# The last three chunks of an outer-product matmul run bank by bank, with the last bank's columns in two parts

### What does this kernel compute?

```python
def _L0_rec_ref(x0, x, W, b):              # x0, x: (2048, 128); W: (256, 128, 128); b: (256,)
    outer = x0[:, :, None] * x[:, None, :]
    out = jnp.einsum('bfp,ofp->bo', outer, W) + b
    return out[:, :, None]
```

### What was edited?

The last three chunks run together, part by part: for one part of PSUM all nine matmuls (three chunks, three products) run one after another, then the next part. There are nine parts: seven whole banks of 512 columns, and the last bank of the second half in two parts of 256 columns, of which the first stands sixth in the order and the second last. TensorE waits for the last chunk's `zl` ahead of all nine parts, and ahead of the last part it also waits for VectorE's copy of the sixth, which lies in the same bank. ScalarE copies and stores the parts 0, 2, 4, 6, 8, VectorE copies the parts 1, 3, 5, 7, and SyncE's queue stores those.

```diff
@@ -52,6 +52,8 @@
 SPLIT_SECOND = SECOND_PIECE - 3
 WARM_UP = 16
+LAST_CHUNKS = 3
 def steps_done(g, j):
...
@@ -121,9 +123,15 @@
             return slice(n * NB, (n + 1) * NB)
-        banks = [(h, n) for n in range(BLOCKS) for h in range(HALVES)]
-        act_banks = range(0, len(banks), 2)
-        dve_banks = range(1, len(banks), 2)
+        MIDDLE = BATCH - NB // 2
+        parts = [(0, 0, NB), (1, 0, NB), (0, NB, 2 * NB), (1, NB, 2 * NB), (0, 2 * NB, 3 * NB),
+                 (1, 3 * NB, MIDDLE), (1, 2 * NB, 3 * NB), (0, 3 * NB, BATCH), (1, MIDDLE, BATCH)]
+        act_parts = range(0, len(parts), 2)
+        dve_parts = range(1, len(parts), 2)
+        EARLY_PART = 5
         def load_unit(queue, to, quarters, halves, u):
...
@@ -182,11 +190,11 @@
             load_group(GROUPS - 1)
-            for copied, i in enumerate(dve_banks):
-                h, n = banks[i]
-                sync.wait_ge(dve_bank_copied, copied + 1)
-                sync.dma_start(out_t[h, :, cols(n)], out_sb[:, h, cols(n)]).then_inc(out_stored, DMA)
-            sync.wait_ge(out_stored, DMA * len(banks))
+            for copied, i in enumerate(dve_parts):
+                h, first, last = parts[i]
+                sync.wait_ge(dve_part_copied, copied + 1)
+                sync.dma_start(out_t[h, :, first:last], out_sb[:, h, first:last]).then_inc(out_stored, DMA)
+            sync.wait_ge(out_stored, DMA * len(parts))
         @block.scalar
         def _(act):
...
@@ -247,14 +255,14 @@
             act.wait_ge(bias_loaded, DMA)
-            for copied, i in enumerate(act_banks):
-                h, n = banks[i]
-                act.wait_ge(bank_done, i + 1)
-                nc.scalar.activation(out_sb[:, h, cols(n)], acc[:, h, cols(n)], ACT.Identity,
-                                     bias=bias[:, h:h + 1]).then_inc(act_bank_copied, 1)
-                act.wait_ge(act_bank_copied, copied + 1)
-                act.dma_start(out_t[h, :, cols(n)], out_sb[:, h, cols(n)]).then_inc(out_stored, DMA)
+            for copied, i in enumerate(act_parts):
+                h, first, last = parts[i]
+                act.wait_ge(part_done, i + 1)
+                nc.scalar.activation(out_sb[:, h, first:last], acc[:, h, first:last], ACT.Identity,
+                                     bias=bias[:, h:h + 1]).then_inc(act_part_copied, 1)
+                act.wait_ge(act_part_copied, copied + 1)
+                act.dma_start(out_t[h, :, first:last], out_sb[:, h, first:last]).then_inc(out_stored, DMA)
         @block.vector
         def _(dve):
...
@@ -351,11 +359,11 @@
                     next_wl(GROUPS - 1, j)
             dve.wait_ge(bias_loaded, DMA)
-            for i in dve_banks:
-                h, n = banks[i]
-                dve.wait_ge(bank_done, i + 1)
-                nc.vector.tensor_scalar(out_sb[:, h, cols(n)], acc[:, h, cols(n)], bias[:, h:h + 1], None,
-                                        ALU.add).then_inc(dve_bank_copied, 1)
+            for i in dve_parts:
+                h, first, last = parts[i]
+                dve.wait_ge(part_done, i + 1)
+                nc.vector.tensor_scalar(out_sb[:, h, first:last], acc[:, h, first:last], bias[:, h:h + 1], None,
+                                        ALU.add).then_inc(dve_part_copied, 1)
         @block.tensor
         def _(pe):
...
@@ -439,14 +447,25 @@
                     chunk(g, j)
                 for j in range(CHUNKS):
                     chunk(g + 1, j)
-            for j in range(CHUNKS - 1):
+            for j in range(CHUNKS - LAST_CHUNKS):
                 chunk(GROUPS - 1, j)
+            def last_product(w, zz, j, part, stop=False):
+                h, first, last = part
+                wj = w[:, j // PIECE, j % PIECE, h * P:(h + 1) * P]
+                return nc.tensor.matmul(acc[:, h, first:last], wj, zz[:, j % RING, first:last], start=False,
+                                        stop=stop, skip_group_check=first == MIDDLE)
             pe.wait_ge(zl_ready, steps_done(GROUPS - 1, CHUNKS - 1))
-            for h, n in banks:
-                product(wh, zh, CHUNKS - 1, h, n)
-                product(wl, zh, CHUNKS - 1, h, n)
-                product(wh, zl, CHUNKS - 1, h, n, stop=True).then_inc(bank_done, 1)
+            for i, part in enumerate(parts):
+                if i == len(parts) - 1:
+                    pe.wait_ge(dve_part_copied, list(dve_parts).index(EARLY_PART) + 1)
+                for j in range(CHUNKS - LAST_CHUNKS, CHUNKS):
+                    last_product(wh, zh, j, part)
+                    last_product(wl, zh, j, part)
+                    done = last_product(wh, zl, j, part, stop=(j == CHUNKS - 1))
+                done.then_inc(part_done, 1)
 def kernel(r_x0, r_x, L0_rec_W, L0_rec_b):
```

More of the change, by code:

```diff
@@ L111, in build @@
     chunk_multiplied = nc.alloc_semaphore("chunk_multiplied")
-    bank_done = nc.alloc_semaphore("bank_done")
-    act_bank_copied = nc.alloc_semaphore("act_bank_copied")
-    dve_bank_copied = nc.alloc_semaphore("dve_bank_copied")
+    part_done = nc.alloc_semaphore("part_done")
+    act_part_copied = nc.alloc_semaphore("act_part_copied")
+    dve_part_copied = nc.alloc_semaphore("dve_part_copied")
     out_stored = nc.alloc_semaphore("out_stored")
```

### What did one profiled run look like?

The page is one execution under the profiler, slowest core; times in us unless marked ns, Lnnn a source line. Parts: engine busy times, 40 slices in busy tenths (PEclk is TensorE's granted clock), DMA queues, the critical chain, the costliest instruction groups (busy, mean ns, idle before and its releaser), DMA issues.

```text
span 710.5 us, 7749 instructions
## 1 busy us (share of the span) xinstructions
PE 703.0 (99%) x3088; PEld 578.3 (81%) x3088; DVE 612.5 (86%) x319; ACT 281.9 (40%) x179; POOL 0.2 (0%) x4
## 2 busy tenths in 40 slices
PE   8999999999999999999999999999999999999997
PEld 5788888888888888888888888888888888888885
DVE  7999999889888888888888889888888988888851
ACT  4454444433443343334334433443344334334421
POOL 0000000000000000000000000000000000000000
PEclk9999999999999999999999999999999999999999
DMA  9920202011020200202012010020101202000003
GB/s 348 362 90 30 89 13 77 30 50 68 30 84 4 89 30 30 89 0 89 30 30 89 17 71 30 30 89 30 59 30 35 83 30 69 20 30 0 1 1 118
DMA packets 11528, 44.16 MB, mean 62 GB/s; under 512 B 1408, under 2 KB 1408, under 8 KB 9600
## 3 DMA queue, kind: packets, MB, share of 16 engines
q1 hardware_dynamic: 10656, 42.47, 17.1%
q10 hardware_dynamic: 864, 1.57, 0.7%
HBM read 41.94 MB, written 2.10 MB: 62 GB/s over the span
## 4 chain that ended last, share of the span: by engine, by line
PE 97%; DVE 2%; DMA 1%; ACT 0%; issue 0%; SPq 0%
PE acc L365 97%; DVE z L284 1%; DVE zl L293 1%; DMA w_raw<-w_first 1%; ACT zh L231 0%; DVE wl L299 0%; DVE x_rot L357 0%; ACT wh L195 0%; SPq L133 0%
## 5 line engine op out<-in xcount | busy, mean ns | idle before, releaser
L204 ACT CAST zh<-z 128x2048 fp32r<-128x2048 f32 x120 | 229.9, 1916 | 382.6 <-PE acc L365 355.1
L275 DVE TENSOR_TENSOR zl<-z,zh 128x2048 fp32r<-128x2048 f32 x120 | 274.8, 2290 | 73.5 <-ACT zh L204 73.4
L365 PE MATMUL acc<-zh,wh 128*128 128x512 f32 x1024 | 275.9, 390 | 1.4 <-ACT zh L231 1.4
L365 PE MATMUL acc<-zh,wl 128*128 128x512 f32 x1024 | 275.4, 389 | 0.0
L267 DVE TENSOR_TENSOR z<-x_rot 128x2048 f32<-128x2048 f32 x120 | 274.2, 2285 | 0.0
L365 PE MATMUL acc<-zl,wh 128*128 128x512 f32 x1024 | 255.8, 389 | 0.0
L365 PEld LDWEIGHTS acc<-zh,wh 128*128 128x128 f32 x1024 | 191.9, 188 | 42.4 <-ACT zh L231 2.6
L365 PEld LDWEIGHTS acc<-zh,wl 128*128 128x128 f32 x1024 | 192.3, 188 | 40.1
L365 PEld LDWEIGHTS acc<-zl,wh 128*128 128x128 f32 x1024 | 192.2, 188 | 40.0
L299 DVE TENSOR_TENSOR wl<-w_raw,wh 128x1024 fp32r<-128x1024 f32 (+2 forms) x34 | 39.3, 1156 | 0.9 <-ACT wh L195 0.9
L195 ACT CAST wh<-w_raw 128x1024 fp32r<-128x1024 f32 (+2 forms) x34 | 33.9, 997 | 2.6 <-DMA w_raw<-w_first 2.6
(11 more groups left out here) (2 smaller groups left out, 0.2 us busy)
## 6 DMA issues: line engine op xcount, KB each, us to landing
w_raw<-w_pieces SPq DMA_DIRECT2D x31, 512.0 KB, 3.3
x_rot<-x_rows SPq DMA_DIRECT2D x15, 1024.0 KB, 4.8
x_rot<-x_halves SPq DMA_DIRECT2D x13, 512.0 KB, 12.5
x_rot<-x_quarters SPq DMA_DIRECT2D x9, 256.0 KB, 5.4
out_t<-x_rot ACTq DMA_DIRECT2D x4, 256.0 KB, 3.4
out_t<-x_rot SPq DMA_DIRECT2D x4, 256.0 KB, 3.6
x_rot<-x_quarters ACTq DMA_DIRECT2D x1, 256.0 KB, 3.2
w_raw<-w_first SPq DMA_DIRECT2D x1, 256.0 KB, 4.3
```

Of the source, the lines that this page charges most:

```text
L204: nc.scalar.copy(zh[:, j % RING, :], z[:, j % RING, :]).then_inc(zh_ready, 1)
L275: nc.vector.tensor_tensor(zl[:, j % RING, :], z[:, j % RING, :], zh[:, j % RING, :].bitcast(f32), ALU.subtract).then_inc(zl_ready, 1)
L365: return nc.tensor.matmul(acc[:, h, cols(n)], wj, zz[:, j % RING, cols(n)], start=start, stop=stop)
```

### What were the times without the change?

| | |
|---|---|
| time, median of 3 runs (lowest, highest) | 712.41 us (712.39, 712.51) |
| the profiled execution: time, span | 712.56 us, 710.5 us |
| TensorE matmuls: busy, instructions | 703.0 us (99%), 3088 |
| TensorE weight loads: busy | 578.3 us (81%) |
| VectorE busy | 612.5 us (86%) |
| ScalarE busy | 281.9 us (40%) |
| granted TensorE clock, mean | 0.999 |
| chain that ended last, share by engine | PE 97%, DVE 2%, DMA 1% |

### What was expected?

TensorE was taken to bound the kernel up to its last matmul, then a 4.95 us tail. Tail 1.55 us shorter, short matmuls +0.12, sum -1.4, with contention -1.3: 711.1 us, range 710.6 to 712.5.

### What happened to the run time?

Change in run time: -0.27%.

| | before | changed |
|---|---|---|
| time, median (lowest, highest), 8 runs each | 712.46 us (712.26, 712.78) | 710.50 us (710.27, 710.97) |
| ratio, 95% interval | | 0.9973 (0.9964 to 0.9981) |
| the profiled execution: time, span | 712.56, 710.5 us | 710.97, 708.9 us |

The account below looks back on a forecast made before the run.

Parts of the forecast that it names:

- the last chunk's low part (`zl`): Before the 72 matmuls of three chunks: needed at about 689.0, written at 688.07, so TensorE shouldn't wait.
- The eighteen matmuls of 256 columns: Last bank's matmuls on TensorE: 0.12 us each, 2.16 us where nine full ones were 2.04, so 0.12 us more.
- The feared case: Short matmuls on TensorE cost 0.227 us like full ones, weight load not hidden: 2.04 us more, 712.9 us; slower overall 0.07.
- The copy of the last part: Tail, ScalarE copying 256 columns: about 0.48 us, an estimate, instead of 0.75.
- the store's term: Tail: last store 3.6 us before; with the queues nearly empty and half the bytes (worth 0.36 us), about 2.3 us.
- issue and end: Tail, beside the last copy and the store's landing: the old tail's 0.6 us stay in the new one.
- contention with the store just ahead: Last store in the tail: a little contention turns the sum of -1.4 us into -1.3 us.
- The forecast gain of 1.3 us in all: Whole kernel: tail 1.55 us shorter, short matmuls 0.12 us more, a little contention; 711.1 us.
- the foot of the range: Low end of the forecast for the whole kernel's time: 710.6 us, of 710.6 to 712.5.

### Why was the prediction right in its mechanism and too small in its size?

The main cause: in the kernel before, the last store was held up by the other stores. Its 256 KB took 3.8 us to land; with the seven stores ahead of it left out they took 2.5 us, and the time fell from 712.45 to 711.31 us with the matmuls and copies as they were. Alone, that store has its packets on the DMA engines for 0.84 us (all 144 between 707.09 and 707.93), and in the kernel before a store left every 0.68 us; seven times 0.16 is 1.1 us, an estimate of what piled up, and the time to landing grew by 1.2 us from the first store (2.6) to the last (3.8). The changed kernel leaves about 2 us between most stores and 0.8 ahead of the last, so none lands later than 2.6 us, and it halves the last one, which lands in 2.0 us.

All runs side by side. The tail is from the start of the last copy to the end of the span; "chunks" says how many chunks run together at the end, part by part, and "nine parts" means that the last bank is cut in two:

| kernel | time us | tail us | last store landed in us |
|---|---|---|---|
| before | 712.46 | 4.95 | 3.8 |
| changed (three chunks, nine parts) | 710.50 | 2.89 | 2.0 |
| three chunks, whole banks | 711.24 | 3.65 | 2.5 |
| one chunk, nine parts | 712.84 | 5.1 | 4.2 |
| two chunks, nine parts | 710.90 | 3.3 | 2.4 |
| changed, last part by VectorE and SyncE's queue | 710.74 | 2.87 | 2.0 |
| before, only the last store | 711.31 | 3.69 | 2.5 |
| one chunk, nine parts, only the last store | 710.69 | 2.82 | 2.0 |

Point by point:

- TensorE was forecast not to wait for the last chunk's low part (`zl`) when three chunks run together. Right: it was written 0.95 us ahead.
- The eighteen matmuls of 256 columns were forecast at 0.12 us each, 0.12 us in all over nine full ones. Right: they start 0.12 us apart, and the matmuls of the last three chunks took 0.13 us longer than before. The feared case, that a weight load of 0.19 us sets the pace of short matmuls, didn't come: the load's recorded time lies over two of them. The Trainium skill's page "TensorE: Matmul & The Clock Gate", section "Back-to-back issue gap", gives 262 cycles for an isolated matmul of 256 columns at 2.4 GHz, an estimate of 109 ns; the trace, with a weight load for each and a granted clock of 1.00, has 120.
- The copy of the last part was forecast at 0.48 us instead of 0.75. Right: 0.47.
- The step that failed is the size of the store's term. The prediction set the last store of before at 3.6 us, between the median and the longest, and that of the changed kernel at 2.3 us, the fastest store of before (2.6 us) less the bytes saved at 350 GB/s. The gain from it was to be 1.3 us. Measured it is 3.8 - 2.0 = 1.8 us: the last store of before landed as late as any of its eight, and half the bytes landed 0.5 us sooner than a whole bank's 2.5, not 0.36 sooner than 2.6. So 0.5 us were missing: 0.3 in the new store, and 0.2 in the old one, which the prediction had put into issue and end (0.6 us, measured 0.4) and so kept in the new tail. Another 0.1 us was taken off for contention with the store just ahead, of which nothing is seen at its distance of 0.8 us: the same store alone took 2.0 us too, while 0.44 us behind a whole bank's it took 2.4. The forecast gain of 1.3 us in all, with 0.5 and 0.1 added, is 1.9, and 1.96 was measured. That put 710.50 us just below the foot of the range, 710.6.

The sum as it came out: copy -0.28, queueing of the last store 3.8 - 2.5 = -1.3, half its bytes 2.5 - 2.0 = -0.5, short matmuls +0.13, together -1.95 us.

The two halves of the change don't add up; each needs to be seen with the other. Spacing alone (three chunks, whole banks) gave -1.23 us. The small last part alone (one chunk, nine parts) gave nothing, 712.84 us with a ratio of 1.0006 (0.9997 to 1.0015), though its last copy was as short as in the changed kernel: a smaller store behind stores that still move ends no sooner. On top of the spacing the same split gave 711.24 - 710.50 = 0.74 us, with the 0.13 us of its short matmuls already paid.

The Trainium skill's page "DMA: Bandwidth & Descriptors", section "Anatomy of one DMA — SWDGE (gpsimd) path", gives a fit for one transfer of the GpSimd path, about 2.0 us fixed and the bytes at 436 GB/s; for these stores that would be estimates of 2.3 us for 128 KB and 2.6 us for 256 KB. They measured 2.0 and 2.5 on the queues of ScalarE and SyncE, and 3.8 for 256 KB with stores 0.68 us apart: the measurement decides, and the largest term here is the other stores.

What stays open is a part of the 0.5 us between the landings of 256 and 128 KB. With each store alone, in the two kernels that keep only the last, the packets of 256 KB lie between 707.09 and 707.93, those of 128 KB between 707.24 and 707.77:

```profile
DMA packets 144, 0.26 MB, mean 312 GB/s; under 512 B 16, under 2 KB 16, under 8 KB 144
...
DMA packets 144, 0.13 MB, mean 247 GB/s; under 512 B 16, under 2 KB 144, under 8 KB 144
```

That explains about 0.3 us (0.84 and 0.53). The other 0.2 us lie behind the last packet: the larger store was issued at 706.25 and landed 2.5 us later, about 0.8 us after its last packet, the smaller was issued at 706.38 and landed 2.0 us later, about 0.6 after it. Why, the traces don't tell. For one chunk in nine parts they tell only in part why its last store lands later than that of the kernel before (4.2 and 3.8 us): its last two stores leave 0.2 us apart (706.0 and 706.20) where before it was 0.74 (705.59 and 706.33), and its packets take 7.36 us of all DMA engines for the same bytes, where before it is 7.1.

### What carries over to other kernels?

Where an engine works to the last microsecond, look at the store that lands last and ask for its own time to landing, not the median of its group; then compare it with that of a store that has the queues to itself. If the two differ, results have to become final further apart than a store moves its bytes (here 0.68 us were too little for 0.84 us of packets, and 1.36 were enough). Reordering the last pieces of work costs nothing where the same work is done in another order and its inputs are ready in time. Making the last piece smaller paid here only after that, and it took a gap to the store just ahead as well.

### What did the runs show of the hardware?

Stores that overlap cost the DMA engines more for the same bytes. Busy time by windows, first the kernel before and then three chunks with whole banks. Behind the window and its length stand the busy us of TensorE, its weight loads, VectorE, ScalarE and GpSimd and the granted TensorE clock; the last two columns are the busy share of the 16 DMA engines and GB/s:

```profile
701.00:710.50 9.50, 4.51 (x20) 3.38 (x19) 3.00 (x4) 2.60 (x4) 0.00 (x0) 0.89 0.75 221
704.00:706.00 2.00, 1.51 (x7) 0.93 (x5) 1.20 (x2) 0.89 (x2) 0.00 (x0) 1.00 1.11 253
706.00:708.00 2.00, 0.00 (x0) 0.00 (x0) 0.30 (x1) 0.00 (x0) 0.00 (x0) 1.00 1.10 353
```

```profile
691.00:709.20 18.20, 14.52 (x65) 11.68 (x63) 3.00 (x4) 2.76 (x4) 0.00 (x0) 0.96 0.31 115
```

Both move the same 2.1 MB. In the kernel before the packets take 0.75 x 9.5 = 7.1 us of all 16 engines, with the stores apart 0.31 x 18.2 = 5.6 us. With both queues busy the share is 1.1, once at 253 GB/s and once at 353, so a full busy share says little about the rate. The second thing is the short matmul: with 256 columns of fp32r and a new weight load for each, the pace falls to 0.12 us, nearly half of 0.227, though each load is recorded as 0.19 us long.
